# Routed mixtures on one core: normalisation without an engine loop, the last sort's weights moved into the experts' block, the first expert's weights copied during the sort

## The chip, the cores and the metric

The kernel runs on one core of a Trainium2 chip. The core has a matmul engine (PE, with a weight load that the profile counts apart as PEld), a vector engine (DVE), a scalar engine (ACT), a general engine (POOL, GpSimd) and a queue engine (SP); each runs its own list of instructions, and they meet only at semaphores. The metric is the device time of one execution in microseconds (us).

## The reference, cut to what matters

x has 8 sequences of 256 tokens of width 256, 2048 tokens in all. Eight layers follow one another: attention and feed-forward, four times. The second, third and fourth feed-forward layers are routed mixtures of 8 experts, two per token; here they are called f1, f2 and f3. The last one is

```python
def f3(x):                       # each layer is x + f(layernorm(x))
    logits = x @ gate_w + gate_b
    p = softmax(logits);  w, e = top_k(p, 2);  w = w / sum(w)
    for each token t, choice c:
        y[t] += w[t,c] * (gelu(x[t] @ w1[e] + b1[e]) @ w2[e] + b2[e])
```

w1 is 256 x 1024 for each expert, w2 is 1024 x 256.

## The kernel before, in words

All of x lies in the on-chip memory SBUF as 16 rows of 128 tokens x 256. Work is cut into blocks. A block gives each engine its list, and ends with a barrier: each engine drains its work and signals, POOL collects the signals and lets all go on (the blocks of the sort, line 2582, leave out POOL's own drain).

`transpose_x` (line 1257) is the first block of each mixture, so it runs three times. DVE works out the mean and reciprocal deviation (`norm.vector`, up to line 105), then writes the 16 normalised rows (lines 1278 to 1281) in an engine loop whose counter lies in a register. PE turns each pair of rows with four 128 x 128 transposes (line 1329) into one of two PSUM buffers; there are eight such groups. ACT copies each group to XT (line 1343), in a loop of its own over pairs of groups. PE waits for both rows of a group, and for the copy of the group two before it. Then PE makes the gate logits (16 matmuls, line 1310), ACT copies them, PE turns them (line 1317). In f1 and f3 SP also stores the rows to DRAM, four rows at a time (line 1293), for later gathers; in f1 and f2 SP loads weights in this block too. A similar stage of an earlier layer, f0 (line 1611), writes the same normalisation out without a loop.

`dispatch` (line 2532) is the sort of f1 and f3. From the logits DVE picks two experts for each token and works out the list of 39 tiles of 128 rows, each tile of one expert: `expert_of` (line 2699), `token_at` (2704, which rows to gather), `list_at` and `result_at` (2712). Then it works out the routing weights (`router.weigh`, line 2715, from line 1763, and two reductions, line 2717). POOL issues the gathers of the first four tiles as soon as `token_at` is known (`first_rows`, line 2776 for f3). In f3 SP loads all w2 in this block (line 2787); w1 was loaded during the attention before it.

`moe_gelu_ffn` (line 2755) runs f3's 39 tiles. PE: `turn` two tiles (line 2858), `up` of tile 0 (line 2867, 16 products), then per step `up` of the next tile, `turn` of the one after, `down` of this one (line 2878). ACT copies turned rows (2901) and applies gelu (2910). DVE copies the weights of the tile's expert out of w1 into one of two halves of `WS` (`copy_w`, line 2932, 2056 columns), reading the expert's number into a register first (line 2807); it weights the bias (2939) and the result (2946). POOL gathers rows four tiles ahead (2773), gathers each tile's routing weights (2824) from `WD`, which SP stores at the head of the block (line 2842) ahead of eight stores of x (2844), and adds results into the output in DRAM (2834). DVE's first two instructions are `copy_w(0, 0)` and `copy_w(1, 1)` (lines 2950, 2951); `up` of tile 0 waits for the first of them and for both `turn`s. PE and DVE wait at the block's head for all loads of w1, w2 and the down bias.

## Time and profile before

| what | us |
|---|---|
| median of 3 runs | 1752.84 (1750.85 to 1754.01) |
| profiled execution, its own time | 1751.1 |
| its span, first to last instruction | 1749.3 |
| mean granted clock of PE | 0.964 of full |
| PE busy / DVE / ACT / POOL | 1594.7 / 950.6 / 560.6 / 679.1 |

Times in the rows are microseconds from the span's start, in one profiled execution. A row of the timeline is one instruction, or several of one line that followed one another (x with their count); the bracket says how long the engine had been idle before it and what ended that. A clock of 1.00 is 2.4 GHz, 0.50 is 1.2 GHz.

### The profile page before, as it was taken

What the parts mean: (1) busy time and instruction counts of PE and PEld (TensorE: products, weight loads), DVE (VectorE), ACT (ScalarE), POOL (GpSimd) and SP (SyncE); (2) the same over time, 40 slices, a digit from 0 to 9 for tenths busy, and PEclk for the clock granted to TensorE, in tenths of its full rate; (3) what the DMA queues carried; (4) which work ended last, traced back from release to release, by engine and by line L of the source; (5) the groups of instructions that cost most, each with busy time, mean ns of one, the idle gap of its engine ahead of it and who ended that gap; (6) DMA issues with size and microseconds to landing.
All of it is one profiled execution on the core that took longest, in us unless ns stands there. A gap on an engine that the chain in (4) does not pass through costs nothing. (4 is left out here: it accounts for less than half of the span.)

```text
span 1749.3 us, 27252 instructions
## 1 busy us (share of the span) xinstructions
PE 1594.7 (91%) x9922; PEld 1184.3 (68%) x9923; DVE 950.6 (54%) x1687; ACT 560.6 (32%) x1152; POOL 679.1 (39%) x503
## 2 busy tenths in 40 slices
PE   8999889799999999889997979999997947999998
PEld 4466777567888888646765744555455626999998
DVE  2799778646666666472348962233247954222222
ACT  3332354331111111233334644222214623333332
POOL 0245324205444444126751312333321405656564
PEclk9999999899999999999998989999998977999999
DMA  7100000130000000132340020000004044221221
GB/s 229 48 19 19 19 1 0 76 117 1 1 1 1 1 1 1 40 151 80 102 148 1 1 111 1 0 1 1 1 0 193 1 191 156 33 37 32 33 35 12
DMA packets 36876, 82.98 MB, mean 47 GB/s; under 512 B 7313, under 2 KB 24209, under 8 KB 34097
## 3 DMA queue, kind: packets, MB, share of 16 engines
q1 hardware_dynamic: 24304, 62.17, 10.0%
q0 software_dynamic: 12480, 19.57, 5.1%
q8 instruction: 61, 1.00, 0.2%
q14 instruction: 31, 0.25, 0.0%
HBM read 66.10 MB, written 16.53 MB: 47 GB/s over the span
## 5 line engine op out<-in xcount | busy, mean ns | idle before, releaser
L722 PE MATMUL a_staging<-a_xT,a_M 128*128 128x256 f32 x768 | 172.3, 385 | 8.2 <-DVE a_V L866 7.5
L915 POOL TENSOR_TENSOR a_rotated<-a_U,a_V 128x512 f32<-128x512 f32 x96 | 122.5, 1278 | 117.4 <-DVE a_V L866 117.4
L722 PEld LDWEIGHTS a_staging<-a_xT,a_M 128*128 128x128 f32 x768 | 143.1, 193 | 36.1 <-DVE a_V L866 10.3
L2867 PEld LDWEIGHTS f_up<-f_rows_t,f_w_static 128*128 128x128 f32 x1248 | 147.7, 195 | 3.4 <-ACT f_rows_t L2901 1.5
L2867 PE MATMUL f_up<-f_rows_t,f_w_static 128*128 128x128 f32 x1248 | 148.0, 278 | 1.2 <-DVE f_w_static L2932 1.2
L2910 ACT ACTIVATE f_hidden<-f_up,f_w_static 128x128 f32<-128x128 f32 x312 | 89.2, 368 | 179.2 <-PE f_up L2867 179.2
L2878 PE MATMUL f_down<-f_w,f_hidden 128*128 x624 | 141.0, 379 | 0.0
L2834 POOL DMA_INDIRECT out_x<-f_rows_out,f_result_at x39 | 91.9, 2356 | 96.7 <-DVE f_rows_out L2946 94.6
L2878 PEld LDWEIGHTS f_down<-f_w,f_hidden 128*128 128x128 f32 x624 | 115.6, 190 | 14.1
L2946 DVE SCALAR_TENSOR_TENSOR f_rows_out<-f_down,f_list_weights,f_bias_weighted 128x256 f32<-128x256 f32 x39 | 18.9, 484 | 182.7 <-PE f_down L2878 182.7
L1239 POOL TENSOR_TENSOR a_S<-a_S,a_rc 128x1024 f32<-128x1024 f32 x32 | 60.3, 1904 | 129.2 <-DVE a_rc L1195 129.2
L2443 DVE TENSOR_TENSOR f_eg<-f_gate_p,f_base_gate 128x512 f32<-128x512 f32 (+1 forms) x48 | 31.0, 646 | 140.0 <-PE f_up_p L2200 120.3
L863 DVE TENSOR_TENSOR a_U<-a_staging,a_trig 128x512 f32<-128x512 f32 x96 | 66.1, 689 | 55.4 <-PE a_staging L722 52.9
L2492 POOL TENSOR_TENSOR f_base_h<-f_base_s,f_base_up 128x512 f32<-128x512 f32 (+1 forms) x24 | 28.4, 1184 | 142.1 <-ACT f_base_up L2373 90.8
L2508 POOL TENSOR_TENSOR f_eh<-f_es,f_eu 128x512 f32<-128x512 f32 (+1 forms) x48 | 56.5, 1177 | 61.5 <-ACT f_es L2419 53.2
L1518 POOL TENSOR_TENSOR f_squares<-f_hidden 128x512 f32<-128x512 f32 x32 | 42.9, 1342 | 88.3 <-DVE f_hidden L1477 88.3
L918 POOL TENSOR_TENSOR a_S<-a_S,a_rc 128x1024 f32<-128x1024 f32 x16 | 30.1, 1902 | 121.2 <-DVE a_rc L883 121.2
L825 ACT ACTIVATE a_PT<-a_turned 128x512 f32<-128x512 f32 x32 | 17.3, 596 | 176.2 <-PE a_turned L771 176.2
L2932 DVE COPY f_w_static<-f_w 128x2056 f32 x39 | 47.9, 1231 | 27.5 <-issue 20.2
L354 PE MATMUL a_scores<-a_keys,a_xT 128*128 128x512 f32 x128 | 58.7, 613 | 1.4 <-ACT a_xT L401 1.4
L872 DVE TENSOR_REDUCE a_mx<-a_scores 128x16 f32<-128x1024 f32 x16 | 19.5, 1220 | 72.1 <-PE a_scores L757 72.1
L2419 ACT ACTIVATE f_es<-f_eg 128x512 f32<-128x512 f32 (+1 forms) x48 | 28.5, 595 | 89.9 <-DVE f_eg L2443 89.9
(381 smaller groups left out, 3600.2 us busy)
## 6 DMA issues: line engine op xcount, KB each, us to landing
f_w<-in_f_w SPq DMA_DIRECT2D x8, 1028.0 KB, 12.0
f_w<-in_f_w SPq DMA_DIRECT2D x8, 1024.0 KB, 11.8
a_raw<-in_a_raw SPq DMA_DIRECT2D x8, 768.0 KB, 4.8
a_raw<-in_a_raw SPq DMA_DIRECT2D x8, 576.0 KB, 6.0
f_rows<-f_xn SPq DMA_DIRECT2D x8, 512.0 KB, 2.9
f_rows_back<-f_results SPq DMA_DIRECT2D x8, 512.0 KB, 8.5
head_weights<-in_f_w SPq DMA_DIRECT2D x8, 384.0 KB, 3.4
f_w_expert<-in_f_we SPq DMA_DIRECT2D x1, 2816.0 KB, 10.5
```

The costliest lines, as they stand in the source:

```text
L354: ins = nc.tensor.matmul(self.SC[:, t, half * 512:(half + 1) * 512], xT[:, k, t * P:(t + 1) * P], self.KP[:, k, b, half * 512:(half + 1) * ...
L722: ins = nc.tensor.matmul(self.STG[:, i % 2, ab * SQ:(ab + 1) * SQ], self.M[:, k, ab, ch * P:(ch + 1) * P], xT[:, b % 2, k, :], start=(k == ...
L863: nc.vector.tensor_tensor(U[:, u], q, tr[:, 0:2, :], ALU.mult).then_inc(r_products, 1)
L915: nc.gpsimd.tensor_tensor(QR[:, ch], U[:, u], V[:, u], ALU.add).then_inc(r_done, 1)
L1239: self.nc.gpsimd.tensor_tensor(S3, S3, self.rc[:, p, t, :, None].to_broadcast([P, H, L]), ALU.mult).then_inc(self.divided, 1)
L1518: nc.gpsimd.tensor_tensor(SQH[:, p, :], HS[:, p, :], HS[:, p, :], ALU.mult).then_inc(sq_done, 1)
L2508: nc.gpsimd.tensor_tensor(self.HE[:, e, 0:w], self.SG[:, e, 0:w], self.UU[:, e, 0:w], ALU.mult).then_inc(self.eh_done, 1)
L2834: nc.gpsimd.indirect_dma_start(rows_out, bass.IndirectOffsetOnAxis(ap=result_at[:, t:t + 1], axis=0), YB[:, t % RING, :], None, bounds_che ...
L2867: ins = nc.tensor.matmul(PH[:, p, ch * P:(ch + 1) * P], WS[:, p, k * GELU_F + ch * P:k * GELU_F + (ch + 1) * P], XGT[:, p, k * P:(k + 1) * ...
L2878: ins = nc.tensor.matmul(PY[:, p, 0:D], HS[:, p, ch * P:(ch + 1) * P], w2.rearrange("p a d -> p (a d)"), start=(ch == 0), stop=(ch == n_ch ...
L2910: nc.scalar.activation(HS[:, p, ch * P:(ch + 1) * P], PH[:, p, ch * P:(ch + 1) * P], ACT.Gelu_apprx_tanh, bias=b1).then_inc(h_done, 1)
L2932: nc.vector.tensor_copy(WS[:, p, :], W1[:, ds(e, 1), :].rearrange("p a d -> p (a d)")).then_inc(w_copied, 1)
```

## The change

Three edits. In `transpose_x` the loops of DVE and ACT are written out, 16 and 8 instructions with fixed addresses. In f3's sort the routing weights are no longer worked out; that step (`weigh`) runs in the experts' block, on DVE after `copy_w(1, 1)`, and SP waits for it (`weighed`) before it stores the weights. And ACT copies the first expert's weights during the sort, as soon as `expert_of` is known (`experts_known`), into `WS0`, which now outlives the sort; DVE no longer does `copy_w(0, 0)`. The loads of w2 and the down bias count on a semaphore of their own. f1's sort keeps its weighing where it was.

```diff
@@ transpose_x, vector engine @@
                 norm.vector(dve)
-                with dve.Fori(0, NT) as t:
-                    row = lambda a: a[:, ds(t, 1), :].rearrange("p a d -> p (a d)")
-                    nc.vector.tensor_scalar(row(xn), row(c.X), c.mean[:, ds(t, 1)], c.rstd[:, ds(t, 1)],
+                for t in range(NT):
+                    nc.vector.tensor_scalar(xn[:, t, :], c.X[:, t, :], c.mean[:, t:t + 1], c.rstd[:, t:t + 1],
                                             ALU.subtract, ALU.mult).then_inc(normed, 1)
@@ transpose_x, scalar engine @@
-                with act.Fori(0, NB // 2) as i:
-                    for p in range(2):
-                        b = 2 * i + p
-                        act.wait_ge(filled, b + 1)
-                        nc.scalar.activation(XT[:, :, ds(b * SQ, SQ)], PX[:, p, :].rearrange("p (k s) -> p k s", k=KC),
-                                             ACT.Copy).then_inc(copied, 1)
+                for b in range(NB):
+                    act.wait_ge(filled, b + 1)
+                    nc.scalar.activation(XT[:, :, b * SQ:(b + 1) * SQ],
+                                         PX[:, b % 2, :].rearrange("p (k s) -> p k s", k=KC), ACT.Copy).then_inc(copied, 1)
@@ dispatch @@
-        router = make_router(tmp)
+        router = make_router(ctx if weigh_later else tmp)
...
+        def weigh(dve):
+            router.weigh(dve)
+            for ch in range(CHOICES):
+                ins = nc.vector.tensor_reduce(weight[:, ch * NT:(ch + 1) * NT], comb[:, :, (2 + ch) * E:(3 + ch) * E],
+                                              AX.X, ALU.add)
+            return ins
@@ dispatch, scalar engine @@
                 if beside:
                     beside.act(act, 1)
+                if first_weights:
+                    act.wait_ge(experts_known, 1)
+                    first_weights(act, expert_of)
@@ dispatch, vector engine @@
-                link(v.tensor_copy(expert_of[:], ef[:]))
+                v.tensor_copy(expert_of[:], ef[:]).then_inc(experts_known, 1)
+                dve.wait_ge(experts_known, 1)
...
-                router.weigh(dve)
-                for ch in range(CHOICES):
-                    v.tensor_reduce(weight[:, ch * NT:(ch + 1) * NT], comb[:, :, (2 + ch) * E:(3 + ch) * E],
-                                    AX.X, ALU.add)
-    return token_at, result_at, place_of, expert_of, weight
+                if not weigh_later:
+                    weigh(dve)
+    return token_at, result_at, weigh if weigh_later else place_of, expert_of, weight
@@ moe_gelu_ffn @@
+        XG, B2, WS0 = sb("rows_in", [P, RING, D]), sb("bias_down", [P, E, D]), sb("w_static0", [P, GELU_STATIC])
+        w2_loaded, w_copied = sem("w2_loaded"), sem("w_copied")
...
+        def first_weights(act, expert_of):
+            act.wait_ge(w_loaded, 16 * E)
+            e = act.value_load(expert_of[0:1, 0:1], min_val=0, max_val=E - 1)
+            nc.scalar.activation(WS0[:], W1[:, ds(e, 1), :].rearrange("p a d -> p (a d)"), ACT.Copy
+                                 ).then_inc(w_copied, 1)
...
-                    sp.dma_start(W2[:, e, :], d["f3_w2"][e]).then_inc(w_loaded, 16)
-                sp.dma_start(B2[:], d["f3_b2"]).then_inc(w_loaded, 16)
+                    sp.dma_start(W2[:, e, :], d["f3_w2"][e]).then_inc(w2_loaded, 16)
+                sp.dma_start(B2[:], d["f3_b2"]).then_inc(w2_loaded, 16)
...
-            XGT, WS = mb("rows_t", [P, 2, D]), mb("w_static", [P, 2, GELU_STATIC])
+            XGT, WS = mb("rows_t", [P, 2, D]), (WS0, mb("w_static1", [P, GELU_STATIC]))
@@ moe_gelu_ffn, sync engine @@
+                    sp.wait_ge(weighed, 1)
                     sp.dma_start(WD.rearrange("(p n) o -> p (n o)", p=P), weight[:]).then_inc(weights_stored, 16)
@@ moe_gelu_ffn, tensor engine @@
-                    pe.wait_ge(w_loaded, all_loaded)
+                    pe.wait_ge(w2_loaded, 16 * (E + 1))
@@ moe_gelu_ffn, vector engine @@
-                    dve.wait_ge(w_loaded, all_loaded)
+                    dve.wait_ge(w_loaded, 16 * E)
...
                     def first():
-                        copy_w(0, 0)
                         copy_w(1, 1)
+                        weigh(dve).then_inc(weighed, 1)
+                        dve.wait_ge(w2_loaded, 16 * (E + 1))
```

## Rows read from the trace of the kernel before

**Rows 1.** Windows: busy us per engine, PEclk, DMA share, GB/s; f1, f3.
```profile
744.00:745.00 1.00, 1.00 (x5) 0.68 (x6) 0.79 (x3) 0.60 (x1) 0.00 (x0) 0.63 1.01 347
1413.90:1420.60 6.70, 6.07 (x24) 4.30 (x24) 5.31 (x14) 2.98 (x5) 0.00 (x0) 0.50 0.47 160
1475.00:1740.00 265.00, 265.00 (x1829) 249.85 (x1829) 70.95 (x109) 94.48 (x332) 154.57 (x105) 1.00 0.21 32
```

**Rows 2.** Timeline (start, us, engine, line, op, [idle before <-releaser]), stage of f3.
```profile
1412.90 0.25 DVE L105 RECIPROCAL rstd<-tmp 128x16 f32<-128x16 f32 x1 [0.28 <-ACT tmp L109]
1413.52 8.21 DVE L1280 TENSOR_SCALAR f_xn<-X,mean,rstd  x16 [0.36 <-DVE rstd L105]
...
1414.54 6.87 PE L1329 MATMUL f_px<-ident,f_xn 128*128 128x128 f32 x28 [5.21 <-DVE f_xn L1280]
...
1421.78 0.66 PE L1329 MATMUL f_px<-ident,f_xn 128*128 128x128 f32 x4 [0.37 <-DVE f_xn L1280]
...
1423.30 1.92 PE L1310 MATMUL f_logit_quarters<-f_xT,small 128*32 128x512 f32 x16 [0.87 <-ACT f_xT L1343]
```

**Rows 3.** Timeline, stage of f1: PE's groups of transposes.
```profile
739.72 5.83 PE L1329 MATMUL f_px<-ident,f_xn 128*128 128x128 f32 x24 [5.26 <-DVE f_xn L1280]
...
746.96 0.66 PE L1329 MATMUL f_px<-ident,f_xn 128*128 128x128 f32 x4 [0.38 <-DVE f_xn L1280]
```

**Rows 4.** Chain of waits (start, us, what), start of f3's experts.
```profile
1457.40 0.56 DVEq L2807
...
1458.42 1.24 DVE f_w_static L2932
...
1459.80 9.84 PE f_up L2867 x64
```

**Rows 5.** Timeline, f0: the same normalisation without a loop.
```profile
214.54 0.25 DVE L105 RECIPROCAL rstd<-tmp 128x16 f32<-128x16 f32 x1 [0.28 <-ACT tmp L109]
214.83 2.67 DVE L1611 TENSOR_SCALAR f_xn<-X,mean,rstd 128x256 f32<-128x256 f32 x8
...
215.62 1.95 PE L1650 MATMUL f_px<-ident,f_xn 128*128 128x128 f32 x8 [1.61 <-DVE f_xn L1611]
...
221.41 1.04 PE L1650 MATMUL f_px<-ident,f_xn 128*128 128x128 f32 x8
```

**Rows 6.** Instruction groups of ACT by form (busy us, mean ns, idle before).
```profile
L1113 ACT ACTIVATE a_S<-a_S 128x1024 f32<-128x1024 f32 x32 | 33.3, 1055 | 0.0
...
L1343 ACT ACTIVATE f_xT<-f_px 128x512 f32 x24 | 14.3, 597 | 16.6 <-PE f_px L1329 16.4
```

**Rows 7.** Waits of the SP queue, f1 (total us, times, longest).
```profile
SPq L1274 <- PEq L1274: 1.6, 1, 1.6
```

**Rows 8.** Timeline, end of f3's sort and start of its experts.
```profile
1451.94 0.18 DVE L2699 CAST f_expert_of<-f_expert_f 128x39 int32<-128x39 f32 x1
...
1454.19 0.20 DVE L2712 SCALAR_TENSOR_TENSOR f_result_at<-f_second,f_expert_f 128x39 uint32<-128x39 f32 x1
...
1454.69 0.98 POOL L2773 DMA_INDIRECT f_rows_in<-f_rows,f_token_at  x1 [0.30 <-issue]
...
1456.54 0.48 DVE L2717 TENSOR_REDUCE f_weight<-f_comb 128x16 f32<-128x128 f32 x2
...
1457.54 1.09 PE L2858 MATMUL f_rows_p<-ident,f_rows_in 128*128 128x128 f32 x4 [5.44 <-PEq L2582]
```

**Rows 9.** Line 2773, f3's second gather (1454.69): time to landing.
```profile
DMA to landing us min/median/max: 2.7/2.7/2.7
```

**Rows 10.** Line 2582 (barrier), Pool, f1: count, ns, first and last start.
```profile
L2582 POOLq EVENT_SEMAPHORE  x2: 17/17/17, 794.2 to 794.3; - x2
```

**Rows 11.** Timeline, f1: the fourth gather of its sort.
```profile
795.09 0.95 POOL L1910 DMA_INDIRECT f_rows_in<-f_rows,f_token_at  x1 [0.30 <-issue]
```

**Rows 12.** Timeline, f3's first tile on DVE.
```profile
1469.25 0.34 DVE L2939 TENSOR_SCALAR f_bias_weighted<-f_bias_down,f_list_weights 128x256 f32 x1
...
1473.43 0.48 DVE L2946 SCALAR_TENSOR_TENSOR f_rows_out<-f_down,f_list_weights,f_bias_weighted 128x256 f32<-128x256 f32 x1 [3.83 <-PE f_down L2878]
```

More of the change, by code:

```diff
@@ L2529, in lora_ffn, with dispatch @@
         low_rank.run()
-def dispatch(c, ctx, name, make_router, loads=None, make_beside=None, first_rows=None, list_at=None):
+def dispatch(c, ctx, name, make_router, loads=None, make_beside=None, first_rows=None, list_at=None, weigh_later=False,
+             first_weights=None):
     nc = c.nc
@@ L2575, in dispatch @@
         PL = sorting[:, 2 * NT * E:2 * NT * E + 3 * NG].rearrange("p (a g) -> p a g", a=3)
-        tokens_known = c.sem(f"{name}_tokens_known")
+        tokens_known, experts_known = c.sem(f"{name}_tokens_known"), c.sem(f"{name}_experts_known")
         chain = c.sem(f"{name}_sort_chain")
@@ L2768, in moe_gelu_ffn @@
         WD = nc.dram_tensor("f3_weights", (CHOICES * NT * P, 1), F32, kind="Internal").ap()
-        XG, B2 = sb("rows_in", [P, RING, D]), sb("bias_down", [P, E, D])
+        XG, B2, WS0 = sb("rows_in", [P, RING, D]), sb("bias_down", [P, E, D]), sb("w_static0", [P, GELU_STATIC])
+        w2_loaded, w_copied = sem("w2_loaded"), sem("w_copied")
         gathered, y_stored = c.f3_gathered, c.f3_stored
@@ L2786, in load @@
                 for e in range(E):
-                    sp.dma_start(W2[:, e, :], d["f3_w2"][e]).then_inc(w_loaded, 16)
-                sp.dma_start(B2[:], d["f3_b2"]).then_inc(w_loaded, 16)
+                    sp.dma_start(W2[:, e, :], d["f3_w2"][e]).then_inc(w2_loaded, 16)
+                sp.dma_start(B2[:], d["f3_b2"]).then_inc(w2_loaded, 16)
             router = lambda tmp: Router(c, tmp, "f3", by_tokens(PL), renorm=True, bias=small[:, KC * EW:KC * EW + E])
             list_at = ctx.enter_context(nc.sbuf_tensor("f3_list_at", [P, NG], U32))
-            token_at, result_at, _, expert_of, weight = dispatch(c, ctx, "f3", router, loads=load, first_rows=first_rows,
-                                                                 list_at=list_at)
+            token_at, result_at, weigh, expert_of, weight = dispatch(
+                c, ctx, "f3", router, loads=load, first_rows=first_rows, list_at=list_at, weigh_later=True,
+                first_weights=first_weights)
         with ExitStack() as m:
@@ L2800, in moe_gelu_ffn @@
             weighted, x_stored, weights_stored = c.f3_weighted, sem("x_stored"), sem("weights_stored")
-            bias_weighted = sem("bias_weighted")
+            bias_weighted, weighed = sem("bias_weighted"), sem("weighed")
             PX, PH, PY = ps("rows_p", [P, 2, 512]), ps("up", [P, 2, n_ch * P]), ps("down", [P, 2, 512])
             y_free = sem("y_free")
-            x_read, xt_copied, w_copied = sem("x_read"), sem("rows_t_copied"), sem("w_copied")
+            x_read, xt_copied = sem("x_read"), sem("rows_t_copied")
             up_ready, h_done, down_done, y_copied = sem("up_ready"), sem("h_done"), sem("down_done"), sem("y_copied")
-            all_loaded = 16 * (2 * E + 1)
             which = lambda eng, g: eng.value_load(expert_of[0:1, ds(g, 1)], min_val=0, max_val=E - 1)
@@ L2867, in up @@
                                 ins = nc.tensor.matmul(PH[:, p, ch * P:(ch + 1) * P],
-                                                       WS[:, p, k * GELU_F + ch * P:k * GELU_F + (ch + 1) * P],
+                                                       WS[p][:, k * GELU_F + ch * P:k * GELU_F + (ch + 1) * P],
                                                        XGT[:, p, k * P:(k + 1) * P], start=(k == 0), stop=(k == KC - 1))
@@ L2908, in gelu @@
                                 act.wait_ge(down_done, g - 1)
-                            b1 = WS[:, p, KC * GELU_F + ch:KC * GELU_F + ch + 1]
+                            b1 = WS[p][:, KC * GELU_F + ch:KC * GELU_F + ch + 1]
                             nc.scalar.activation(HS[:, p, ch * P:(ch + 1) * P], PH[:, p, ch * P:(ch + 1) * P],
@@ L2927, in _ @@
                 def _(dve):
-                    dve.wait_ge(w_loaded, all_loaded)
+                    dve.wait_ge(w_loaded, 16 * E)
                     def copy_w(g, p):
                         e = which(dve, g)
-                        nc.vector.tensor_copy(WS[:, p, :], W1[:, ds(e, 1), :].rearrange("p a d -> p (a d)")
+                        nc.vector.tensor_copy(WS[p][:], W1[:, ds(e, 1), :].rearrange("p a d -> p (a d)")
                                               ).then_inc(w_copied, 1)
```

## Prediction

> **What bounds the kernel now.** I first read the windows by stretch: from 1475 to 1740 us the matmul engine PE is busy for all 265.00 us at full clock [rows 1]. That is the steady part of the last mixture (f3), and none of its 39 steps is edited: the copy of an expert's weights costs the same there, from one tensor or from two. So only stretches where PE waits can give time. The change touches four: the normalise-and-transpose stage ahead of each of the three mixtures (f1, f2, f3), and the seam between f3's sort and its experts' block.
>
> In the stage of f3 the timeline shows the vector engine (DVE) issuing 16 normalised rows in a loop, PE turning them in 8 groups of four transposes, then the logits [rows 2]. The first row starts 0.37 us after the reciprocal has ended (1412.90 + 0.25 to 1413.52). Sixteen rows take 8.21 us, 0.513 us apart, though one instruction takes 0.41. PE follows group by group: first at 1414.54, last at 1421.78, 7.24 us for 7 intervals, 1.03 each, two row periods. The logits start 0.86 us after the last group's matmuls end, once ScalarE (ACT) has copied it. f1 shows the same 7.24 us, 739.72 to 746.96 [rows 3]; f2 is a third of the pattern.
>
> But PE isn't as idle there as "two rows per group" suggests. The granted clock is 0.50 (1.2 GHz) from 1413.9 to 1420.6, after 5.21 us in which PE had nothing to do, and PE counts 6.07 of those 6.70 us as busy [rows 1, 2]. That decides how much a quicker DVE is worth.
>
> At the seam, the chain of waits of the first experts runs over DVE alone: register load of the expert number at 1457.40, weight copy from 1458.42 for 1.24 us, then PE's up product at 1459.80 [rows 4].
>
> **The change part by part.** *Rows written out.* It removes the register steps between rows, three times sixteen. The nearest row is f0, an earlier stage with the same instruction on the same shape without a loop: 8 rows in 2.67 us, 0.33 apart, the first 0.04 us after its reciprocal (214.54 + 0.25 to 214.83), PE 0.79 us later [rows 5]. In f3 these are 0.37 and 1.02 (1413.52 to 1414.54). So PE starts (0.37 - 0.04) + (1.02 - 0.79) = 0.56 us earlier in each stage: 1.68 for three. The loop of ACT goes too; ACT waits for PE before each copy, so I cost that at nothing. If that cover were gone, a copy is 0.597 us [rows 6], 0.1 below even the shortest group spacing that I use.
>
> *The intervals.* DVE could then feed a group each 0.67 us, but PE can't take it while its clock is half: eight transposes back to back took 1.95 us in f0 at the half clock, 0.975 a group, and 1.04 us later at the full one, 0.52 a group [rows 5]. At full clock the next limit is the pair of PSUM buffers that PE and ACT hand to each other: (0.66 of PE + 0.597 of ACT + two hand-overs of about 0.1) / 2 = 0.73 [rows 2, 6]; ACT alone could do 0.60. I take 0.70. In f3 the clock rose 6.06 us after PE began (1414.54 to 1420.6) [rows 1, 2]: 6.06 / 0.975 = 6.2 intervals at half clock, 0.8 x 0.70 = 0.56 for the rest, 6.62 in place of 7.24: a gain of 0.62. In f1 the mean of 0.63 in the slice 744 to 745 puts the rise at 744.74 [rows 1], 5.02 after 739.72 [rows 3]: 5.15 intervals, then 1.85 x 0.70 = 1.30, 6.32 in all, a gain of 0.92. For f2 I take f1's. Together 2.46.
>
> How long the rise takes is the unknown. If all 7 intervals run at half clock, a stage gains 7 x (1.03 - 0.975) = 0.39; if the rise came 3.5 us after the start (well under the 5.02 of f1), 3.5 + 3.41 x 0.70 = 5.9, gain 1.35. With the start, a stage lies between 0.95 and 1.9. Below nothing it goes only if the products behind it slow down (rival B). The Trainium skill, "TensorE: Matmul & The Clock Gate" (The HAM clock gate), says that the moment of the change is free of the kernel's own timing and varies from run to run, so a count of slow matmuls shouldn't be fitted; the two rises here, 5.02 and 6.06 us after the start, agree, and by the page the sum could take any value in those bounds.
>
> What is late next in the stage? Its closing barrier also waits for the stores of the rows: in f1 the SP queue saw them landed and then still waited 1.6 us for PE [rows 7]. The stores are issued earlier with the rows, the last almost 3 us earlier, and PE only some 1.4, so they stay hidden; after that f1's loads of expert weights merely start sooner behind them. Uncovered, they could cost at most what they lag, which I put at 0.
>
> *The seam.* DVE loses ten weighing instructions and their wait ends, from 1454.39 to 1457.02 [rows 8], and ACT gains a wait, a register load and one copy of 2056 columns. expert_of is there at 1452.12 [rows 8]; the register load cost DVE 1.02 us (1457.40 to 1458.42) [rows 4]. ACT's copy isn't in the trace. From 0.597 at 512 columns and 1.055 at 1024 (from SBUF to SBUF) [rows 6] the slope is 0.89 ns a column, giving 1.98 at 2056; from below stands DVE's own 1.24 [rows 4], from above I put twice my value, 4.0. I take 2.0, since both ACT rows are of the engine itself: 1452.12 + 1.02 + 2.0, done at about 1455.2, barrier at 1455.4 instead of 1457.3. Even the upper end gives 1457.2, the barrier of now.
>
> Then the gathers decide. The second one is issued at 1454.69 and lands 2.7 us later, 1457.4 [rows 8, 9]; PE turns tiles 0 and 1 before the first product. Four transposes took PE 1.09 us from 1457.54 [rows 8]; the two of tile 1 take 0.55, so the product starts at 1457.4 + 0.6 = 1458.0 instead of 1459.80: 1.8, rounded to 1.75. The lower bound: Pool, whose four gathers are queued ahead of its part of the barrier, might reach it only with the fourth, at about 1457.2, so the barrier stays and just the copy goes: the turning ends at 1458.63, the product starts at 1458.7, 1.1. Against that, in f1 Pool did its barrier at 794.2 while its fourth gather began only at 795.09 [rows 10, 11]. And PE's first products run at half clock: should the rise not come sooner with them, half of the gain is lost, 0.55 at worst.
>
> *What is moved behind it.* DVE now queues copy 1 (to about 1458.1), ten weighing steps (2.63 us) and the new wait for w2, whose loads are out of the way (PE and DVE already waited for them before the block's first work). SP waits for the weighing before it stores the weights: issued near 1460.8, not 1457.35, with the eight stores of X behind it, all 3.4 us later. Pool's queue waits for that store ahead of the list-weight gathers, and behind them stand the row gathers of tiles 5 on and the scatters. The first user is the bias weighing, at 1469.25 now, and its result waits for the down product until 1473.43 [rows 12]: over 4 us of slack. Cost 0; if the slack were gone, up to the 3.4.
>
> **The sum.** 1.68 + 2.46 + 1.75 = 5.9 us. Against the profiled execution (span 1749.3, its own time 1751.1) that gives 1745.2; it lies 1.7 below the median of 1752.84, so for the median I say 1746.9.
>
> **The rivals.** *A, the half clock swallows it:* the rise comes so late that a stage gains 0.95 only, and Pool and the clock hold the seam to 0.55: 3 x 0.95 + 0.55 = 3.4, 1749.4. For it: PE is at 0.975 of 1.03 already. Against: the rises at 5.02 and 6.06 us, and f1's barrier. *B, slower:* if, with gaps gone, the clock doesn't rise before the transposes end, the logits that now run at full clock (1.92 us [rows 2]) take twice as long, and the last group and the four transposes after the logits 0.975 each, not 0.66: per stage -0.95 + 1.92 + 2 x 0.32 = +1.61, three times 4.8, less 1.75: +3.1, 1755.9. It decides from a rise later than about 7.8 us after PE's start (8 x 0.975); no rise here took more than 6.06, and PE would be fuller, not emptier. *C, the clock stays up:* PE's pause ahead of the stage shrinks from 5.21 to 4.65 us; if that no longer lets the clock drop, all intervals take 0.70, 2.34 + 0.56 = 2.9 a stage, 8.7 + 1.75 = 10.4, 1742.4. The same page of the Trainium skill (The HAM clock gate) ties the drop to an idle stretch; here pauses of 5.2 us brought it in every stage, and no run shows 4.65.
>
> **How the numbers follow.** Forecast 0.65, A 0.22, B 0.06, C 0.07. Best bounds (1.9 x 3 + 1.75 = 7.5) and worst (2.9 + 0.55 = 3.4), widened by half the spread of the runs shown (1.6) for the phase of the clock, give 1743.7 to 1751.0, leaving out C and B. A measurement here tells 0.2% (3.5 us, below 1749.3 or above 1756.3) from no change. Faster by more: the forecast with C and a little under A's half edge, 0.71; slower by more, from the tail of B, 0.04; the rest 0.25.
>
> **What would show it.** Rows of the three stages 0.33 to 0.36 us apart; first to last group 6.3 to 6.6 us, not 4.9 and not 7.24; clock 0.50 for most of it; logits still 1.92. At the seam an ACT copy near 2.0 us, ended before the second gather lands, PE's first up product some 3.4 us after that gather's issue, now 5.1. PE's steady stretch still full. I am wrong if the groups keep 1.03 apart, if logits lengthen, or if PE waits for a gather after tile 4.

## The result, and where the time went

| | median us | range | ratio to before [95% interval] |
|---|---|---|---|
| before (four executions beside it) | 1751.84 | 1750.11 to 1754.01 | |
| changed | 1740.21 | 1739.63 to 1741.20 | 0.9934 [0.9916, 0.9951] |
| forecast | 1746.9 | 1743.7 to 1751.0 | |

The change gives 11.6 us. The forecast was 5.9, and the time lies below its range. Of the 6.7 us between the forecast and the result, 1.0 is the base: the kernel before took 1751.84 us beside the changed one, and the forecast started from 1752.84. The page of the changed kernel gives span, busy time and granted clock in 40 slices:

```profile
span 1739.1 us, 26984 instructions
...
PE 1588.9 (91%) x9922; PEld 1182.4 (68%) x9923; DVE 946.0 (54%) x1686; ACT 561.3 (32%) x1153; POOL 670.8 (39%) x503
...
PEclk9999999899999999999998989999998987999999
```

PE's busy time fell by 5.8 us (from 1594.7) though no matmul was removed. To see where time went, I set the start of DVE's first step in f1's stage to zero in both traces (736.29 and 738.36 us; nothing edited lies ahead of it) and cut what follows at starts of instructions (all in us):

| stretch | before | after | gain | forecast |
|---|---|---|---|---|
| f1: stage | 15.87 | 14.38 | 1.49 | 1.48 |
| f1: sort | 42.41 | 41.44 | 0.97 | 0 |
| f1: experts to the third tile | 8.38 | 7.10 | 1.28 | 0 |
| f1: the rest, and the attention behind it | 223.76 | 223.89 | -0.13 | 0 |
| f2: stage | 15.49 | 14.02 | 1.47 | 1.48 |
| f2: experts | 273.75 | 272.06 | 1.69 | 0 |
| attention | 95.21 | 95.17 | 0.04 | 0 |
| f3: stage | 15.81 | 13.66 | 2.15 | 1.18 |
| f3: sort to first up product | 32.83 | 30.98 | 1.85 | 1.75 |
| f3: first up product to first result | 13.63 | 12.21 | 1.42 | 0 |
| sum | 737.14 | 724.91 | 12.23 | 5.89 |

The spans differ by 10.2, which is 12.23 less the 2.07 by which f1's stage began later in the execution that was profiled after. The four edited stretches gave 6.96 us, and 5.27 came out of stretches in which no instruction of PE was changed. (In the last row DVE now also does the weighing; PE doesn't wait for it there.) From here on the clock is called low where the granted clock is 0.50, and a stretch with a low clock is called half-clock.

**The edited stages.** The timeline of the changed kernel, PE in f1's stage, then DVE and PE in f3's (line 1279 is the normalisation, 1328 the transposes, 1309 the logits; compare [rows 2, 3]):

```profile
741.18 6.26 PE L1328 MATMUL f_px<-ident,f_xn 128*128 128x128 f32 x28 [4.66 <-DVE f_xn L1279]
747.66 0.63 PE L1328 MATMUL f_px<-ident,f_xn 128*128 128x128 f32 x4 [0.22 <-ACT f_xT L1340]
749.07 1.93 PE L1309 MATMUL f_logit_quarters<-f_xT,gate 128*32 128x512 f32 x16 [0.78 <-ACT f_xT L1340]
...
1408.46 5.26 DVE L1279 TENSOR_SCALAR f_xn<-X,mean,rstd 128x256 f32<-128x256 f32 x16
...
1409.25 3.57 PE L1328 MATMUL f_px<-ident,f_xn 128*128 128x128 f32 x16 [4.66 <-DVE f_xn L1279]
...
1413.01 1.22 PE L1328 MATMUL f_px<-ident,f_xn 128*128 128x128 f32 x8 [0.20 <-ACT f_xT L1340]
...
1414.42 1.21 PE L1328 MATMUL f_px<-ident,f_xn 128*128 128x128 f32 x8 [0.20 <-ACT f_xT L1340]
...
1416.41 1.92 PE L1309 MATMUL f_logit_quarters<-f_xT,small 128*32 128x512 f32 x16 [0.78 <-ACT f_xT L1340]
```

Rows are 5.26 / 16 = 0.33 us apart, DVE is no longer what a group waits for: the releaser of the last groups is ACT's copy. In f3 the first four groups ran back to back, then two and two follow 1.41 apart (1413.01 to 1414.42), 0.70 a group. The windows of the changed kernel (columns as in [rows 1]):

```profile
739.98:746.81 6.83, 5.63 (x24) 4.47 (x25) 5.52 (x17) 3.07 (x6) 0.00 (x0) 0.50 1.01 356
1408.99:1412.41 3.42, 3.16 (x14) 2.73 (x15) 3.42 (x12) 1.34 (x3) 0.00 (x0) 0.50 0.47 158
1451.06:1453.37 2.31, 2.31 (x12) 2.31 (x12) 1.99 (x8) 1.67 (x2) 1.91 (x2) 0.50 0.39 112
1462.00:1727.00 265.00, 265.00 (x1835) 250.00 (x1834) 72.14 (x110) 93.07 (x328) 146.91 (x106) 1.00 0.21 32
```

In f1 the clock rose 5.63 us after PE's first group (741.18 to 746.81), in f3 3.16 after it (1409.25 to 1412.41), where it had been 6.06 before. Counted from the stage's own start, f1's rise did not move at all: 744.74 - 736.29 = 8.45 us before, 746.81 - 738.36 = 8.45 after, though PE began 0.61 earlier. The window of the kernel before, up to that rise:

```profile
737.92:744.74 6.82, 5.02 (x20) 3.59 (x20) 5.10 (x13) 2.48 (x5) 0.00 (x0) 0.50 0.78 281
```

The steady part is full as it was. The logits took 1.92 to 1.93.

**The seam.** Timelines of the changed kernel's engines around the start of f3's experts, put in order of time (line 2707 `expert_of`, 2787 ACT's copy, 2781 row gathers, 2873 turning, 2882 up product, 2857 the moved store, 2838 its first gather, 2954 the bias weighing; compare [rows 4, 8, 12]):

```profile
1445.06 0.18 DVE L2707 CAST f_expert_of<-f_expert_f 128x39 int32<-128x39 f32 x1
...
1446.17 1.92 ACT L2787 ACTIVATE f_w_static<-f_w 128x2056 f32 x1 [7.79 <-DVE f_expert_of L2707]
...
1447.82 0.98 POOL L2781 DMA_INDIRECT f_rows_in<-f_rows,f_token_at  x1 [0.30 <-issue]
1449.10 1.72 POOL L2781 DMA_INDIRECT f_rows_in<-f_rows,f_token_at  x1 [0.30 <-issue]
...
1449.35 0.69 PE L2873 MATMUL f_rows_p<-ident,f_rows_in 128*128 128x128 f32 x2 [4.12 <-DMA f_rows_in<-f_rows,f_token_at]
1450.58 0.69 PE L2873 MATMUL f_rows_p<-ident,f_rows_in 128*128 128x128 f32 x2 [0.54 <-DMA f_rows_in<-f_rows,f_token_at]
1451.06 8.41 PE L2882 MATMUL f_up<-f_rows_t,f_w_static 128*128 128x128 f32 x64
...
1453.25 0.33 SPq L2857 DMA_DIRECT2D f_weights<-f_weight  x1
...
1455.68 0.95 POOL L2838 DMA_INDIRECT f_list_weights<-f_weights,f_list_at  x1 [2.34 <-DMA f_weights<-f_weight]
...
1459.92 0.35 DVE L2954 TENSOR_SCALAR f_bias_weighted<-f_bias_down,f_list_weights 128x256 f32 x1
```

PE's turning waits for the gathers, not for ACT's copy or the barrier, and the up product starts 0.48 us after the start of the second turning. Its 64 matmuls took 8.41 instead of 9.84 [rows 4], because the clock rose 2.31 us after the first of them (1451.06 to 1453.37), 5.15 before (1459.80 to 1464.95).

**The unedited stretches.** Timeline of the kernel before: f1's first tiles (lines 1993 and 2002), and a place in f2's experts (2286, 2200), with PE's pauses in brackets; then the windows of the two half-clock stretches in them:

```profile
794.72 0.41 PE L1993 MATMUL f_rows_p<-ident,f_rows_in 128*128 128x128 f32 x2 [1.73 <-PEq L2582]
795.31 0.44 PE L1993 MATMUL f_rows_p<-ident,f_rows_in 128*128 128x128 f32 x2 [0.18 <-DMA f_rows_in<-f_rows,f_token_at]
796.28 2.71 PE L2002 MATMUL f_up_e<-f_w_expert,f_rows_t 128*128 x4 [0.54 <-ACT f_rows_t L2053]
...
1269.26 2.70 PE L2286 MATMUL f_out<-f_bd,f_low 128*128 128x256 f32 x8 [2.48 <-DVE f_low L2457]
1271.76 1.91 PE L2200 MATMUL f_gate_p<-f_low_masked,f_b 128*128 128x512 f32 x2
```

```profile
795.94:799.35 3.41, 3.07 (x7) 1.97 (x8) 0.00 (x0) 0.55 (x2) 2.01 (x3) 0.50 0.31 87
1270.40:1273.81 3.41, 3.41 (x7) 2.01 (x7) 1.78 (x6) 0.00 (x0) 0.00 (x0) 0.50 0.00 0
```

The same instructions in the changed kernel (their line numbers are lower by 3):

```profile
794.34 0.41 PE L1990 MATMUL f_rows_p<-ident,f_rows_in 128*128 128x128 f32 x2 [1.73 <-PEq L2587]
794.92 0.44 PE L1990 MATMUL f_rows_p<-ident,f_rows_in 128*128 128x128 f32 x2 [0.17 <-DMA f_rows_in<-f_rows,f_token_at]
795.90 1.45 PE L1999 MATMUL f_up_e<-f_w_expert,f_rows_t 128*128 x4 [0.54 <-ACT f_rows_t L2050]
...
1266.25 1.99 PE L2283 MATMUL f_out<-f_bd,f_low 128*128 128x256 f32 x8 [2.48 <-DVE f_low L2454]
1268.08 1.02 PE L2197 MATMUL f_gate_p<-f_low_masked,f_b 128*128 128x512 f32 x2
```

The pauses are the same to the hundredth, 1.73 and 2.48 us, and the instructions are the same; before, the clock fell behind them and four products took 2.71 us; in the changed kernel it didn't and they took 1.45. Put together from windows of half a microsecond, PE's clock was low for 92.1 us from f1's stage to f3's first result before and for 75.1 after: two stretches gone (f1's first tiles, f2's experts), three shorter (f1's sort, f3's stage, f3's sort with its first products). In f1's sort the clock fell 42.6 us after the stage's start in both kernels (at 778.88 and 780.94), though the work there came 1.49 us earlier, and it stayed low for 6.8 us before and 3.4 after. The windows of these stretches, of the kernel before and then of the changed one:

```profile
778.88:785.70 6.82, 6.02 (x25) 4.64 (x26) 6.25 (x21) 0.00 (x0) 0.00 (x0) 0.50 0.00 0
```

```profile
780.95:784.35 3.40, 3.12 (x14) 2.68 (x15) 3.00 (x13) 0.00 (x0) 0.00 (x0) 0.50 0.00 0
```

### The profile page after: what moved, and what is told of

It reads as the page before. It is cut to its first block and busy times, and to the rows that moved or that the text cites. A ratio compares the mean times of both kernels' runs of the same rounds, so it can differ in the third digit from the quotient of the medians.

```text
span 1739.1 us, 26984 instructions
## 1 busy us (share of the span) xinstructions
PE 1588.9 (91%) x9922; PEld 1182.4 (68%) x9923; DVE 946.0 (54%) x1686; ACT 561.3 (32%) x1153; POOL 670.8 (39%) x503
## 5 line engine op out<-in xcount | busy, mean ns | idle before, releaser
L2848 POOL DMA_INDIRECT out_x<-f_rows_out,f_result_at x39 | 83.7, 2146 | 98.8 <-DVE f_rows_out L2961 96.8
L872 DVE TENSOR_REDUCE a_mx<-a_scores 128x16 f32<-128x1024 f32 x16 | 19.5, 1220 | 72.1 <-PE a_scores L757 72.1
L779 PE MATMUL a_turned<-a_values,a_PT 128*128 128x256 f32 x256 | 56.7, 379 | 0.7 <-ACT a_PT L825 0.7
## 6 DMA issues: line engine op xcount, KB each, us to landing
f_w<-in_f_w SPq DMA_DIRECT2D x8, 1028.0 KB, 11.8
```

Source lines behind the costliest of these rows:

```text
L779: ins = nc.tensor.matmul(self.TR[:, 0, t * D:(t + 1) * D], PT[:, j, t * P:(t + 1) * P], self.VP[:, b, j, :], start=(j == 0), stop=(j == NP ...
L2848: nc.gpsimd.indirect_dma_start(rows_out, bass.IndirectOffsetOnAxis(ap=result_at[:, t:t + 1], axis=0), YB[:, t % RING, :], None, bounds_che ...
```

## The experiments

Every kernel was timed in five rounds against the kernel before on the same chip. "Late by" compares a landmark with the changed kernel, both from f1's stage on, in the profiled executions; a landmark is the start of an instruction that all kernels have. In the sixteen traces f1's stage itself begins 734.6 to 738.4 us after the span's start, with nothing edited ahead of it, so the time of a single execution can carry 3.8 us that the landmarks leave out. What d1 to d4 and w2 to w6 add is work of no use.

**One part alone, and both kernels again.** a1 is the kernel before with only `transpose_x` of the diff, a2 with all of the diff but that; a3 and a4 are the changed kernel and the kernel before once more.

> The kernel before with only the written-out rows and copies of transpose_x. Theory S (the sum was right, and the rest of the measured 11.6 us is half-clock time lost or won in places that the change doesn't edit): from reciprocal to logits each stage is 1.2 to 2.2 us shorter, 4 to 5 in all; the time falls by these 4 to 5 us plus or minus what the clock does elsewhere (some 3 us either way), and that remainder shows as a different total of half-clock time. Theory M (the terms themselves were sized too small by half): the three stages alone are some 8 us shorter, the half-clock time outside them is that of before, and the time falls by 8.

> The kernel before with only the seam's edits (weights made in the experts' block, first expert's weights copied by ACT in the sort). Theory S: from the start of f3's sort to the first up product 1.85 us less, 30.7 where before had 32.5; the time falls by 1.85 plus or minus what the clock does in the first experts. Theory M: the time falls by some 3.6 us, also with the clock rising as late in the first experts as before. If the parts simply add, this gain and that of the rows alone sum to 11.6.

> The changed kernel once more. Both theories: 1738 to 1743 us. Theory S: another execution may have its half-clock stretches at other places, so landmarks outside the edits move by up to a few us against the first profile of it, while the three stages and the seam stay; theory M: all landmarks as in the first profile within 0.5 us.

> The kernel before, unchanged: how far two executions of one program lie apart. Both theories: 1749 to 1755 us. Theory S: the total of half-clock time differs from the 126 us of the first profile by several us, and the span with it; theory M: it is the same within 2 us.

| kernel | median us | ratio [95%] | f3's first result from f1's stage on, us |
|---|---|---|---|
| a1, rows alone | 1742.71 | 0.9944 [0.9931, 0.9958] | 727.60 |
| a2, seam alone | 1749.26 | 0.9984 [0.9975, 0.9993] | 734.56 |
| a3, both | 1739.80 | 0.9930 [0.9917, 0.9944] | 724.95 |
| a4, before | 1751.81 | 0.9999 [0.9990, 1.0008] | 737.17 |

By medians the rows give 9.2 us (1751.89 beside them), the seam 2.6, together 11.8, and both at once 12.1. So the parts add up, and the gain that I had missed hangs on the rows: in a1's trace the three stages give 5.3 us (5.1 in the changed kernel), and f1's sort, f1's first tiles and f2's experts give 0.97, 1.2 and 1.7, though a1 changes nothing there. a2 has none of these three. So theory S holds by its stages (M wanted 8 us of them), but the remainder, 3.9 us, is more than the 3 that it allowed. What a2 has beyond the seam's 1.8 is 0.8 in the first up products, 9.03 us for the 64. And a3 repeats the landmarks of the changed kernel within 0.1 us, a4 those of before: the half-clock stretches from f1 on stand at the same places in both traces of a kernel. For a3 that is what theory M expected, not S. In a4 the low time in all differs by 7 us from the first trace, as S had it, but all of that lies ahead of f1's stage (41.0 us against 34.1).

**The seam, halved.** s1 is the changed kernel with the weighing back in the sort; ACT's copy stays.

```diff
-                if not weigh_later:
-                    weigh(dve)
+                weigh(dve)
...
-                    sp.wait_ge(weighed, 1)
...
-                        weigh(dve).then_inc(weighed, 1)
```

> The changed kernel with the weighing put back into f3's sort (the copy of the first expert's weights stays with ACT). By the prediction's own steps the barrier is then where it was (about 1.4 us later than in the changed kernel), the turning of tiles 0 and 1 takes 1.09 us behind it, and the first up product starts 1.1 us earlier than in the kernel before, not 1.85: 0.75 us slower than the changed kernel, 1741.0. Rival: the gathers hold the product back, not the barrier; then it starts when it does in the changed kernel (31.0 us after the sort's start) and the time is the same, 1740.2. If the clock's rise in the first products decides instead, the difference at the first result would be more than at the first product.

Measured 1740.33 us, 0.9942 [0.9929, 0.9956]; its five times lie in two groups (1739.6 to 1740.3, 1743.0 to 1743.1), so the time doesn't tell it from the changed kernel. In the profiled execution, 1740.0 us, f1's stage began at 734.6, 3.8 earlier than in the trace of the changed kernel. The landmarks do tell them apart. Timeline of s1:

```profile
1446.97 1.09 PE L2871 MATMUL f_rows_p<-ident,f_rows_in 128*128 128x128 f32 x4 [5.45 <-PEq L2587]
1448.11 9.75 PE L2880 MATMUL f_up<-f_rows_t,f_w_static 128*128 128x128 f32 x64
```

The barrier is late again and PE turns both tiles in one go, 1.09 us, as before [rows 8]. From the sort's start the product is late by 0.75 us, as my steps gave: without the moved weighing the barrier decides, with it the gathers. The first result, though, is late by 2.1, because these 64 products take 9.75 us instead of 8.41.

**Only later.** If half-clock time in unedited parts depends on when the work arrives, being late should bring it back. d1 repeats ACT's copy of f1's logits twice, ahead of the copy that counts.

```diff
+                    late = c.sem("late") if name == "f1" else None
+                    for i in range(2 if name == "f1" else 0):
+                        nc.scalar.activation(LT[:], PQ[:], ACT.Copy).then_inc(late, 1)
+                        act.wait_ge(late, i + 1)
                     nc.scalar.activation(LT[:], PQ[:], ACT.Copy).then_inc(quarters_copied, 1)
```

> The changed kernel with two extra copies of f1's logits on ACT, 1.3 us more on the path at the end of f1's stage and nowhere else, so that f1's sort starts almost as late against its stage as in the kernel before. Theory S (what f1's sort and first experts gained, 0.97 and 1.3 us, came from meeting the clock's changes at another moment): these gains go again, the time rises by 1.3 plus 1 to 2.5, to 1742 to 1744, and the half-clock stretches of before in f1's sort and first experts are back. Theory W (the unedited stretches gained because work in them got shorter or loads came earlier): the time rises by 1.3 alone, to 1741.1.

Measured 1744.04 us, 0.9960 [0.9946, 0.9973], 3.8 us above the changed kernel and so not theory W's 1741.1. In the trace the sort starts 1.26 late, the experts 2.38, the third tile 3.67. But PE's own pause ahead of the turning had grown too, and the timeline of d1 shows a low clock right behind it (line 1816; four such products take 1.95 us where the clock is full):

```profile
750.70 0.66 PE L1316 MATMUL f_logits<-ident,f_logits_t 128*128 128x128 f32 x4 [1.97 <-ACT f_logits_t L1348]
751.68 3.51 PE L1816 MATMUL f1a_gate<-f_xT,f_w 128*128 128x512 f32 x4 [0.32 <-PEq L1274]
...
796.05 2.71 PE L2003 MATMUL f_up_e<-f_w_expert,f_rows_t 128*128 x4 [0.53 <-ACT f_rows_t L2054]
```

So d3 keeps the delay and fills that pause on PE:

```diff
...
+                    for _ in range(6 if name == "f1" else 0):
+                        nc.tensor.matmul(warm[:, 0:P], c.ident[:], c.ident[:], start=True, stop=True)
                     pe.wait_ge(quarters_copied, 1)
```

> The changed kernel with the two extra copies of f1's logits (1.26 us on the path, work of no use), and with 6 matmuls of no use on PE beside them (6 x 0.22 = 1.3 us), so that PE's own pause in front of the turning of the logits stays near 0.7 us. It tells apart the two readings of the run that had the copies alone and lost 3.7 us by f1's third tile. Theory (arrival): the half-clock stretches lie where the work arrives at, so being 1.26 us late is enough; f1's experts and first tiles lose another 1 to 2.4 us: third tile 2.5 to 3.7 us later than in the changed kernel, low clock at 795 to 799 back, and the kernel 3 to 4 us slower, 1743 to 1744. Rival (pause): the longer pause of PE, 1.96 us, brought the additional half-clock time; with the pause filled the kernel loses the 1.26 us alone: 1741.5, third tile at 64.2 us after the stage's start.

Timeline of d3, the same three places:

```profile
752.30 0.66 PE L1319 MATMUL f_logits<-ident,f_logits_t 128*128 128x128 f32 x4 [0.43 <-ACT f_logits_t L1351]
753.28 1.95 PE L1819 MATMUL f1a_gate<-f_xT,f_w 128*128 128x512 f32 x4 [0.32 <-PEq L1275]
...
797.64 2.71 PE L2006 MATMUL f_up_e<-f_w_expert,f_rows_t 128*128 x4 [0.56 <-ACT f_rows_t L2057]
```

The low clock behind the pause is gone, and the first tiles still take 2.71 us: third tile late by 3.83, the clock low from 797.4 to 800.8. In f1's sort it is low for 6.8 us again, as before the change. In this execution being 1.26 us late was enough. The times are less clear: three executions took 1741.2 to 1741.5, which is the rival's number, two 1744.7 and 1745.4, the profiled one among them (median 1741.53, 0.9947 [0.9933, 0.9961]). A trace as long as this one from f1's stage on would come to 1741.4 only if that stage began near 733.7, earlier than in any of the sixteen traces. The theory's mechanism is shown in the trace; that it strikes in every execution is not.

d2 and d4 are the same pair in f2.

> The changed kernel, with two more copies of the logits ahead of the one that counts, in f2 alone: work of no use, on the path, 2 x 0.63 = 1.26 us. Theory (clock): where the half-clock stretches lie in the work depends on when the work arrives; f2's experts are 1.7 us shorter in the changed kernel because a half-clock stretch of 3.4 us near 1270 is gone. Arriving 1.26 us later, they should get it back: f2's experts 273.7 us instead of 272.06, and the kernel some 2.9 us slower than the changed one, 1743.1. Rival (work alone): the gain in f2's experts has another cause that stays; 1.26 us slower, 1741.5, and no low clock near 1268 to 1272.

> The same in f2: two extra copies of its logits and 6 matmuls of no use beside them. The run with the copies alone had a half-clock stretch at the head of f2's experts, 1036.9 to 1043.8, and lost 4.3 us by the next attention. Theory (pause): that stretch follows the longer pause; with the pause filled it is gone and the next attention starts 1.3 us later than in the changed kernel (574.2 us after f1's stage), up to 2.9 if the stretch of the kernel before near 1270 comes back instead. Rival (arrival): the stretch stays, 577.2. In f3's stage, which then arrives 1.3 us later: theory (arrival) some more of the half-clock stretch falls on the groups, 0 to 1 us.

d2: 1746.53 us, 0.9971 [0.9960, 0.9981]; d4: 1741.47, 0.9939 [0.9924, 0.9954]. The head of f2's experts, first in the timeline of d2, then in that of d4:

```profile
1036.34 0.66 PE L1316 MATMUL f_logits<-ident,f_logits_t 128*128 128x128 f32 x4 [1.96 <-ACT f_logits_t L1348]
1037.63 3.75 PE L2201 MATMUL f_gate_p<-f_xT,f_wg 128*128 128x512 f32 x4 [0.63 <-PEq L1274]
```

```profile
1037.73 0.66 PE L1319 MATMUL f_logits<-ident,f_logits_t 128*128 128x128 f32 x4 [0.43 <-ACT f_logits_t L1351]
1039.02 1.96 PE L2204 MATMUL f_gate_p<-f_xT,f_wg 128*128 128x512 f32 x4 [0.63 <-PEq L1275]
```

In d2 the price was larger than I expected (6.3 us, not 2.9) and stood in another place: a low clock at the head of f2's experts, not the one near 1270. d4 shows why: with the pause filled the attention behind f2 is late by 1.28 us only, just the added work. Here the longer pause was the cause, and being late brought back nothing in f2's experts. f3's stage took 0.72 us longer in d2 and 0.65 in d4, though both leave it alone; there being late was enough again. In d4 the first result is late by 2.6, the added work's 1.28 and half-clock time from f3's stage on.

**PE kept at work.** w2 is the changed kernel with 22 matmuls of the identity on PE ahead of the first group in each stage; w4 is the kernel before with the same.

```diff
...
+                for _ in range(22):
+                    nc.tensor.matmul(warm[:, 0:P], c.ident[:], c.ident[:], start=True, stop=True)
                 for b in range(NB):
```

> The changed kernel with 22 matmuls of no use on PE ahead of the first group in each of the three stages, in the pause in which PE waits for the normalisation. Theory S: the clock then stays up in the stages, the 7 intervals take some 4.9 to 5.2 us (6.5, 6.4 and 5.8 now), 3 to 4 us less in all, and time about 1736, plus or minus 2 for the clock elsewhere. Theory H (the buffers between PE and ACT, not the clock, set the pace of the groups): the intervals stay, the time stays within 1 us.

> The kernel before with the same 22 matmuls ahead of each stage. Theory S: there DVE's loop sets the pace, so the 7 intervals stay at 7.24 us with the clock up; what changes is only the clock after the stages, 2 us either way around 1751.8. Theory H gives the same 7.24 us and 1751.8 within 0.5. Against the changed kernel with these matmuls it shows what the written-out rows are worth at full clock: by S 2.9 us a stage.

w2: 1743.77 us, 0.9954 [0.9941, 0.9968]; w4: 1752.75, 1.0003 [0.9994, 1.0012]. Timeline of w2, f1's stage:

```profile
736.18 5.15 PE L1322 MATMUL f_warm<-ident 128*128 128x128 f32 x44 [1.83 <-PEq L696]
741.17 1.04 PE L1331 MATMUL f_px<-ident,f_xn 128*128 128x128 f32 x8
742.55 1.11 PE L1331 MATMUL f_px<-ident,f_xn 128*128 128x128 f32 x8 [0.34 <-DVE f_xn L1280]
```

At full clock two groups take 1.38 us (741.17 to 742.55), 0.69 for one, near the 0.70 that I had taken, and first group to logits takes 6.09 us instead of 7.89. But 22 matmuls take 5.15 us (two records each, 0.234 us for one) and put the first group off by 2.15, so the stage lost 0.36, and a half-clock stretch near 1267 was back in f2's experts. The forecast of 1736 missed by 8 us, though its reading of the clock held. In w4 the logits start at 12.20 us after the stage's start, as before: while DVE's loop sets the pace, a full clock is worth nothing. That is why the written-out rows and the clock have to be costed together.

w3 adds to w2 such matmuls in f3's sort, 80 ahead of the listing products and 20 behind them; w6 is the changed kernel with 45 and 12 there and nothing in the stages.

```diff
...
+                for _ in range(45 if weigh_later else 0):
+                    nc.tensor.matmul(warm[:, 0:P], c.ident[:], c.ident[:], start=True, stop=True)
...
                 ins.then_inc(listed, 1)
+                for _ in range(12 if weigh_later else 0):
+                    nc.tensor.matmul(warm[:, 0:P], c.ident[:], c.ident[:], start=True, stop=True)
```

> As the changed kernel with the matmuls ahead of the stages, and also 80 + 20 of them in f3's sort where PE waits for DVE and for the block's end. Theory S: the first experts of f3 start at full clock, their first 64 up products take 7.15 us, not 8.4, and the turning of the first tiles 0.4 less: 1.3 to 1.8 us below the kernel with warm stages alone, about 1734.5. Theory H: within 0.5 us of it, or slower, since the listing products wait behind the added ones.

> The changed kernel with the matmuls of no use in f3's sort alone (45 ahead of the listing products, 12 behind them), the stages untouched. Up to f3's sort it is the changed kernel, so nothing before it should move. Theory: the first experts' products run at full clock, first up product to first result 11.2 us instead of 12.2, and the listing products are not late (they were 4 us late behind 80): 1.0 us faster, 1739.2. Rival: the clock falls again in the pause of some 4 us behind the listing products, or PE's queue delays the turning; then the time is that of the changed kernel or some tenths above.

w3: 1745.06 us, 0.9963 [0.9949, 0.9976]. First up product to first result took 11.21 us, not 12.21, but 80 matmuls ran 19.5 us and held up the listing: sort to up product 34.99 instead of 30.98. Its forecast, 1734.5, missed by 10.6. w6: 1739.29, 0.9925 [0.9911, 0.9938], not to be told from the changed kernel; the listing is not late, but behind the last 12 matmuls PE still paused 1.73 us and then 0.77, the clock was low from 1449.6 to 1453.0, and the first products took 8.44 us. The rival was right.

w5 has 11 ahead of each stage's groups, and 45 and 12 in f3's sort.

> The changed kernel with matmuls of no use on PE in its pauses, sized by their measured 0.234 us: 11 (2.6 us) ahead of the first group of each stage, 45 (10.5 us) ahead of f3's listing products, 12 (2.8 us) behind them. Theory (clock decides the stages): first group to logits 6.1 us instead of 7.9 in f1, f2 and 7.2 in f3, with no delay of the first group, and first up product to first result 11.2 instead of 12.2: 1.8 + 1.8 + 1.1 + 1.0 = 5.7 us faster than the changed kernel, 1734.5, less up to 4 where half-clock stretches come back in unedited parts, as they did with 22. Rival: 2.6 us of matmuls aren't enough to bring the clock up before the groups; then the stages stay at 7.9 and the time at 1739 to 1740.

Measured 1733.41 us (1732.84 to 1734.76), 0.9899 [0.9884, 0.9914], faster than the changed kernel (0.9934 [0.9916, 0.9951]) by 6 to 7 us. Timeline of w5, f1's stage and f3's first products:

```profile
735.80 2.69 PE L1322 MATMUL f_warm<-ident 128*128 128x128 f32 x22 [1.83 <-PEq L696]
738.63 5.53 PE L1331 MATMUL f_px<-ident,f_xn 128*128 128x128 f32 x32
744.93 1.92 PE L1310 MATMUL f_logit_quarters<-f_xT,gate 128*32 128x512 f32 x16 [0.78 <-ACT f_xT L1343]
...
1442.90 0.41 PE L2881 MATMUL f_rows_p<-ident,f_rows_in 128*128 128x128 f32 x2 [0.66 <-PEq L2591]
...
1444.09 7.31 PE L2890 MATMUL f_up<-f_rows_t,f_w_static 128*128 128x128 f32 x64
```

The first group isn't late (2.83 us after the stage's start, as in the changed kernel), first group to logits takes 6.30 us, and the 64 up products 7.31. From f1's stage on the clock is low for 37.6 us, not 75.1. By landmarks to the first result the three stages give 1.58, 1.56 and 0.85 us, f1's sort 1.49, the first products 1.11; f2's experts take back 1.69, since a half-clock stretch stands in them again (1259.6 to 1263.0): 5.5 in all. No run has the 11 matmuls ahead of the stages alone; those in f3's sort alone gave nothing (w6).

## Why the prediction was wrong, point by point

- **Rows written out:** right. PE starts 0.61, 0.57 and 0.55 us earlier in the three stages (0.56 each in the sum), rows 0.33 apart as in f0 [rows 5], and a group takes 0.70 at full clock.
- **The intervals:** near in f1 and f2, first group to logits 0.88 and 0.90 us less (0.92 each), wrong in size in f3: 1.60 instead of 0.62. The step that failed here is "In f3 the clock rose 6.06 us after PE began", carried over to the changed kernel as if the rise kept its distance from PE's start. In f3 it came 3.16 after it, past my early end (3.5 us, 1.35), so the stage's 2.15 lies past the bound of 1.9. In f1 it came 5.63 after it, not 5.02, as it stayed 8.45 us behind the stage's start. That f1 came out so near is in part luck: six half-clock intervals took 0.94 us each, not 0.975, all seven took 6.48, not 6.32, and the way from the last group to the logits, which the sum left as it was, gave 0.12.
- **The seam:** right, 1.85 against 1.75. ACT's copy took 1.92 us (2.0 taken). The second gather, issued at 1447.82, let PE turn at 1450.58, 2.76 later (2.7 taken), and the product came 0.48 behind it (0.6). s1 shows that the barrier would have cost 0.75 of it.
- **The moved store:** right at nothing. From the sort's start (1420.08, before 1426.97) the store came 33.17 us after it instead of 30.38, so 2.8 later (3.4 taken). POOL waited 2.34 us for it, and the bias weighing still followed DVE's copy at once. The weighing is nine instructions in the rows, not ten; its time, 2.63 us before and 2.60 after, is not touched by that.
- **Everything else at nothing:** this is the step that failed most. "So only stretches where PE waits can give time. The change touches four" left out that PE's clock isn't a property of a stretch. f1's sort, f1's first tiles, f2's experts and f3's first products gave 0.97 + 1.28 + 1.69 + 1.42 = 5.36 us with PE's instructions unchanged. For the first products I had looked at the clock as a loss alone ("half of the gain is lost, 0.55 at worst"); the rise came 2.84 us nearer to their start, and that was a gain of 1.42. I had listed the stage's rise as the unknown and widened the range for the clock's phase by 1.6 us, half the spread of the runs shown, which says nothing of what a shift of all later work does. With the 0.97 that f3's stage gave beyond its term, this is the whole miss in the traces: 5.89 + 0.10 + 0.97 + 5.27 = 12.23, where 0.10 is what the seam gave beyond its term.
- **The rivals:** A didn't happen (no stage gave less than 1.47). B didn't: the logits kept 1.92 us. C didn't in the form stated, since the clock was low in each stage after a pause of 4.66 us, though its time, 1742.4, was nearest. None of the three had the mechanism that decided, a changed clock in unedited work.
- **What is shown, and what isn't.** Shown: the missing gain is time at the higher clock. In f1's first tiles and f2's experts it stands behind the same pauses (the rows above); in f1's sort the clock is low for 3.4 us less, and in f3's first products it rises 2.84 us nearer to their start. The first three come with the rows (a1) and not with the seam (a2), and a delay alone takes f1's two back (d3's trace). Not shown: which shift takes back f2's 1.69 us. Its experts start later than in the changed kernel by 1.3 us in d4 and 3.5 in d1 and d3, with no half-clock stretch behind the pause of 2.48; they start 2.1 later in w2, 5.1 later in the kernel before and 4.9 earlier in w5, with one. So it doesn't grow with the shift, and what decides stays open.

The Trainium skill, "TensorE: Matmul & The Clock Gate" (The HAM clock gate), says that the ramp costs under 1% of a usual kernel and varies from run to run, so that a count of slow matmuls shouldn't be fitted. No run here shows the whole cost; the 5.3 us that came back in unedited stretches are 0.3% of the span, and nearly half of what the change gave. The variation shows ahead of f1's stage, where the low time differs by 7 us between before and a4. From f1 on it doesn't: before and a4, and likewise the changed kernel and a3, have each fall and rise at the same distance from f1's stage within 0.03 us. Here the measurement decides, for these four traces; that the times of d3 lie 3 us apart suggests that it isn't so in every execution. A saving of 7 us on the path was worth 11 to 12 in all nine executions of the changed kernel (1739.4 to 1741.2).

## What to carry to other kernels

Where PE pauses often, cost an edit twice: the time it takes off the path, and what the shift does to the clock in the work behind it. The second was 5.3 of 12.2 us here, and delays cost more than themselves (d3's trace), so a range without it is too narrow on both sides. Read the pauses and the granted clock behind them over the whole rest of the kernel, not of the edited stretch alone. Where a pause ahead of a PE-bound stretch is known, matmuls of no use that just fill it can be worth half as much again as the edit (w5: 2.7 us ahead of each stage and some in f3's sort, 6 to 7 us beside the edit's 11.6), but too many are a loss (w2: 5.15 us ahead of each stage, 3.6 slower), and they give nothing where another engine sets the pace (w4).

## What the runs showed of the hardware

- The same pause of PE (1.73 us in f1, 2.48 in f2) was followed by a fall of its clock in one kernel and by none in the other, at the same places in both traces of each.
- A delay of 1.26 us cost 3.8 by the third tile in d3's trace, where PE's pause had been filled. In d2, where the pause had grown to 1.96 us, the same delay cost 6.3 in time, and with the pause filled (d4) 1.3.
- In f1's stage the clock rose 8.45 us after the stage's start in the traces of before and after alike, though PE had begun 0.61 us earlier.
- A matmul of the 128 x 128 identity in f32 took 0.23 to 0.24 us at full clock (w2: 22 in 5.15 us; w6: 12 in 2.90, at 1444.37).
- A gather issued beside DVE's copy of 2056 columns kept POOL for 1.72 us (1449.10); its neighbours took 0.98 and 0.95.
